# Slot lists from running counts, selected by matmul during the expert stage, in place of one-hot matrices in the attention rounds

### Which function is being tuned?

```python
flat_e = top_i.reshape(-1)                       # 8192 tokens x 8 choices
tok = jnp.arange(T * K) // K
onehot = jax.nn.one_hot(flat_e, E, dtype=jnp.int32)
pos = jnp.sum(jnp.cumsum(onehot, axis=0) * onehot, axis=-1) - 1
valid = pos < C                                  # C = 256
loc = flat_e * C + jnp.minimum(pos, C - 1)
xg = zeros.at[where(valid, loc, E * C)].set(x2[tok])[:E * C].reshape(E, C, d)
h = silu(einsum('ecd,edf->ecf', xg, w_gate)) * einsum('ecd,edf->ecf', xg, w_up)
y = einsum('ecf,efd->ecd', h, w_down)            # weighted, then added per token
```

### What does the change do?

Per round, DVE writes the choices as 0 or 1 into an array of all 64 token tiles, `chosen_all`, and adds a running count of earlier tiles, `before_all`. The list itself is made per pair of experts: one matmul turns the choices of two experts into running counts along the 128 tokens of each of the 64 tiles, and a second adds the earlier tiles' count. DVE marks which tile holds each of the 256 places, a matmul selects that tile's row of counts for each place, and DVE counts how many entries are short of the place, which is the token number in the tile. Three pairs' lists are made before the expert stage, and each later list (`g + 3`) in pair `g`: rows in its half 0, selection and list in its half 1, in banks 0 and 1. The rounds lose one trailing round, and the buffer `f_odd` of the last stage moves into the weight buffers.

```diff
@@ TensorE, attention rounds
-                    if m == 0 and live(q3):
-                        nc.tensor.matmul(pos, before_h[:, :], chosen[:, :, :], start=True, stop=False)
-                        for s in range(TILES - 1):
...
-                    if m >= 4 and live(q3):
-                        for i in range(2 * TOPK):
-                            last = nc.tensor.matmul(bank[7][:, 0:BLOCKS], hot_place[:, c % 3, i // 2, :, i % 2],
-                                                    hot_block[:, c % 3, i // 2, :, i % 2],
...
@@ TensorE, experts
+            def rows_of(n, at):
+                two = bass.ds(n * 2, 2)
+                rows = bank[at][:, 0:LROW]
+                nc.tensor.matmul(rows, chosen_all[:, two, :].rearrange("p e t -> p (e t)"), upto_h[:, :],
+                                 start=True, stop=False)
+                nc.tensor.matmul(rows, before_all[:, two, :].rearrange("p e t -> p (e t)"), ones_h[:, :],
+                                 start=False, stop=True).then_inc(S("list_rows_ps"), 1)
+            def select(n, b, at):
+                wait(pe, "list_set", 1, n, 1)
+                wait(pe, "list_read", 1, n, 1)
+                for r in range(2):
+                    part = slice(ALL_TILES * r, ALL_TILES * (r + 1))
+                    for h in range(HALVES):
+                        last = nc.tensor.matmul(bank[at[r]][:, P * h:P * (h + 1)], in_tile[part, b, P * h:P * (h + 1)],
+                                                list_rows[part, b, 2:2 + P], start=True, stop=True)
             def tokens_in(g, r):
                 wait(pe, "gathered%d" % r, 32, g, 32)
+                if r == 0 and not (isinstance(g, int) and (g == 0 or not exists(g + 2))):
+                    wait(pe, "list_read", 1, g, 3)
+                if r == 1 and not (isinstance(g, int) and (g == 0 or not exists(g + 2))):
+                    wait(pe, "listed", 1, g, 3)
...
                 for u in range(2):
+                    if u == 1 and exists(g + 3):
+                        if r == 0:
+                            rows_of(g + 3, 0)
+                        else:
+                            select(g + 3, 0, (0, 1))
@@ DVE, attention rounds
-                                nc.vector.tensor_tensor(hot[:, c % 3, :, :, :], ramp,
-                                                        by_two[:, :, None, :].to_broadcast([P, TOPK, P, 2]),
-                                                        ALU.is_equal).then_inc(S(made), 1)
...
+                            for s in range(TILES):
+                                wait(dve, "before_done", TILES, q3, s)
+                                nc.vector.tensor_tensor(before_all[:, :, bass.ds(q3 * TILES + (s + 1), 1)],
+                                                        before_all[:, :, bass.ds(q3 * TILES + s, 1)],
+                                                        chosen_all[:, :, bass.ds(q3 * TILES + s, 1)], ALU.add
+                                                        ).then_inc(S("before_done"), 1)
@@ DVE, experts
+            def in_tiles(n, b):
+                nc.vector.tensor_scalar(from_lo[:, :], ramp_h[:, :], list_ends[:, b, 0:1], None, ALU.is_ge
+                                        ).then_inc(S("list_from"), 1)
+                nc.vector.scalar_tensor_tensor(in_tile[:, b, :], ramp_h[:, :], list_ends[:, b, 1:2], from_lo[:, :],
+                                               ALU.is_lt, ALU.mult).then_inc(S("list_set"), 1)
+            def make_list(n, at):
+                wait(dve, "list_sel_ps", 1, n, 1)
+                for c in range(2 * HALVES):
+                    h = c % HALVES
+                    last = nc.vector.tensor_scalar(compared[:, c, 0:P - 1],
+                                                   bank[at[c // HALVES]][:, P * h:P * (h + 1) - 1],
+                                                   room[:, h:h + 1], None, ALU.is_ge, ALU.add,
+                                                   accum_out=list_at[:, c:c + 1])
+                last.then_inc(S("list_counted"), 1)
+                for r in range(2):
...
+                nc.vector.tensor_tensor(rows_u[:, bass.ds(n * (2 * HALVES), 2 * HALVES)], list_id[:, :],
+                                        list_dummy[:, :], ALU.add).then_inc(S("listed"), 1)
...
                     weigh(g, r)
+                    if r == 1 and exists(g + 3):
+                        in_tiles(g + 3, 0)
                     if exists(after(g, r)[0]):
                         gu_split(*after(g, r))
                     dn_split(g, r)
+                    if r == 1 and exists(g + 3):
+                        make_list(g + 3, (0, 1))
                     product(g, r)
@@ ACT, experts
+            def rows_in(n, b, at):
+                nc.scalar.activation(list_rows[:, b, 0:LROW], bank[at][:, 0:LROW], ACT.Relu, bias=cap_f, scale=-1.0)
+                nc.scalar.copy(list_ends[:, b, :], bank[at][:, 0:2]).then_inc(S("list_read"), 1)
```

More of the change, by code:

```diff
@@ L20 @@
 BF16 = mybir.dt.bfloat16
-F16 = mybir.dt.float16
-I32 = mybir.dt.int32
 U32 = mybir.dt.uint32
@@ L41 @@
 DUMMY = CAP
+ALL_TILES = TOKENS // P
+LROW = P + 1
 FINAL = 2
@@ L112, in attention_router_moe @@
         causal_h = sb("causal_h", [P, P], BF16)
-        before_h = sb("before_h", [P, P], BF16)
-        ones_h = sb("ones_h", [P, P], BF16)
-        ramp_h = sb("ramp_h", [P, P, 2], F16)
+        upto_h = sb("upto_h", [P, LROW], BF16)
+        ones_h = sb("ones_h", [P, LROW], BF16)
+        ramp_h = sb("ramp_h", [P, CAP], BF16)
         const_f = sb("const_f", [P, 5, P])
-        local_id = sb("local_id", [P, TILES])
-        slot_base = sb("slot_base", [P, TILES, E])
-        empty_row = sb("empty_row", [P, P])
+        room = const_f[:, 4, 0:2]
+        dummy_at = const_f[:, 4, 2:6]
+        tile_at_e = const_f[:, 4, 6:7]
+        cap_f = const_f[:, 4, 7:8]
+        chosen_all = sb("chosen_all", [P, E, ALL_TILES], BF16)
+        before_all = sb("before_all", [P, E, ALL_TILES], BF16)
+        list_rows = sb("list_rows", [P, 3, LROW + 1], BF16)
+        list_ends = sb("list_ends", [P, 3, 2])
+        from_lo = sb("from_lo", [P, CAP], BF16)
+        in_tile = sb("in_tile", [P, 3, CAP], BF16)
+        compared = sb("compared", [P, 2 * HALVES, P], BF16)
+        list_at = sb("list_at", [P, 2 * HALVES])
+        list_dummy = sb("list_dummy", [P, 2 * HALVES])
+        list_id = sb("list_id", [P, 2 * HALVES])
         eps_pow = sb("eps_pow", [P, TILES])
@@ L209, in attention_router_moe @@
         l_left = sb1("l_left", [P, TILES, E])
[L210 to L224, removed]
+        ramp_f = sb1("ramp_f", [P, HALVES, P])
         zeros = l_left[:, :, :].rearrange("p t e -> p (t e)")
@@ L235, in attention_router_moe @@
         h_lo = sb("h_lo", [P, 2, KF * CAP], F32R)
[L236 removed]
         bank = [ctx.enter_context(nc.psum_tensor(f"bank{i}", [P, 512], F32)) for i in range(8)]
         for name in (
[L240 to L241 removed]
+            "before_done", "list_counted", "list_from", "list_placed", "list_read", "list_rows_ps", "list_set", "list_sel_ps",
+            "listed", "added0", "added1", "bias_loaded", "c_norm_done", "c_rstd_done",
+            "c_sq_done", "c_ssq_done", "c_var_done", "chT_done", "chT_ps",
             "chosen_done", "compressed", "const_done", "const_loaded", "dn_hi_done", "dn_lo_done",
[L243 removed]
+            "dn_loaded0", "dn_loaded1", "dummy_stored", "odd_zeroed", "f_summed", "exp_done", "f_mv_done",
             "f_rstd_done", "f_shift_done", "f_stats_done", "f_var_done", "final_done", "fold_step", "fold_ps",
@@ L284, in rounds @@
         def rounds(eng, body):
-            for p in (-1, 0, 1, 2):
+            for p in (-1, 0, 1):
                 body(p)
-            with eng.Fori(3, PAIRS - 2) as p:
+            with eng.Fori(2, PAIRS - 2) as p:
                 body(p)
-            for p in (PAIRS - 2, PAIRS - 1, PAIRS, PAIRS + 1):
+            for p in (PAIRS - 2, PAIRS - 1, PAIRS):
                 body(p)
@@ L307, in experts @@
             body(1)
-            with eng.Fori(2, LAST - 1) as g:
+            with eng.Fori(2, LAST - 2) as g:
                 body(g)
-            body(LAST - 1)
-            body(LAST)
+            for g in (LAST - 2, LAST - 1, LAST):
+                body(g)
         def final_buf(i):
@@ L315, in final_buf, with odd_buf @@
             return (x_sb, x1_sb)[at // TILES][:, at % TILES:at % TILES + FINAL, :]
+        def odd_buf(i):
+            half = (w_gu[:, :, :], gu_lo[:, :, :].bitcast(F32))[i // (RING // 2)]
+            n, at = FINAL * D, i % (RING // 2)
+            return half.rearrange("p r n -> p (r n)")[:, n * at:n * (at + 1)].rearrange("p (s d) -> p s d", d=D)
         def final_rounds(eng, body):
@@ L371, in _ @@
                 load_x(0, m)
[L372 to L375, removed]
+            sp.dma_start(ramp_f[:, :, :], const[5:7, :, :].rearrange("c p n -> p c n")).then_inc(S("route_loaded"), 16)
             sp.wait_ge(S("zeros_ready"), 1)
@@ L421, in _ @@
                 load_dn(0, r)
```

(178 more changed lines are left out.)

22 lines of the change are left out of this document (6 added, 16 removed).

### What did one profiled run look like?

How to read it: one execution, slowest core, us unless ns; L and a number is a source line. 1 busy time by engine, 2 the same in 40 slices (tenths; PEclk the granted TensorE clock), 3 DMA queues, 4 the chain that set the end, 5 groups by cost and what they waited for, 6 DMA issues and landing times.

```text
span 1264.6 us, 23584 instructions
## 1 busy us (share of the span) xinstructions
PE 1031.5 (82%) x6578; PEld 866.6 (69%) x6578; DVE 876.3 (69%) x1772; ACT 707.4 (56%) x1218; POOL 841.8 (67%) x957
## 2 busy tenths in 40 slices
PE   6798998998988874599999999999999999950000
PEld 5555656666655553599999999999999999950000
DVE  2234687788677567577777777777777777727675
ACT  0255585776767655466566565565665655613333
POOL 0346577677676643377877877777888899645554
PEclk8887888989778565799999999999999999985555
DMA  8436566566546431599999999999999999969999
GB/s 278 175 115 234 172 236 230 173 222 228 187 151 221 176 137 42 173 278 286 286 287 291 285 283 289 288 283 285 288 283 291 287 287 289 239 94 396 402 404 365
DMA packets 124510, 313.46 MB, mean 248 GB/s; under 512 B 21936, under 2 KB 23472, under 8 KB 115248
## 3 DMA queue, kind: packets, MB, share of 16 engines
q1 hardware_dynamic: 95792, 241.60, 55.7%
q0 software_dynamic: 28672, 71.32, 23.1%
HBM read 208.48 MB, written 104.40 MB: 247 GB/s over the span
## 4 chain that ended last, share of the span: by engine, by line
PE 76%; POOL 6%; DVE 5%; DMA 4%; issue 4%; ACT 3%; SPq 1%; DVEq 0%; POOLq 0%; ACTq 0%
PE bank L660 29%; PE bank L674 14%; PE bank L645 5%; PE bank L628 4%; PE bank L530 4%; PE bank L599 4%; PE bank L610 2%; PE bank L609 2%; PE bank L553 2%; DMA out<-x_sb 2%; PE bank L519 2%; ACT x_sb L1164 2%; DVE y_sb L772 2%; POOL f_shift L1315 2%; PE bank L617 1%
## 5 line engine op out<-in xcount | busy, mean ns | idle before, releaser
L660 PE MATMUL bank<-xgT_hi,gu_lo 128*128 128x256 f32 x1024 | 290.5, 284 | 0.0
L660 PE MATMUL bank<-xgT_hi,gu_hi 128*128 128x256 f32 x1024 | 290.5, 284 | 0.0
L660 PE MATMUL bank<-xgT_lo,gu_hi 128*128 128x256 f32 x1024 | 290.5, 284 | 0.0
L660 PEld LDWEIGHTS bank<-xgT_lo,gu_hi 128*128 128x128 f32 x1024 | 196.9, 192 | 2.4
L660 PEld LDWEIGHTS bank<-xgT_hi,gu_lo 128*128 128x128 f32 x1024 | 196.9, 192 | 2.4
L660 PEld LDWEIGHTS bank<-xgT_hi,gu_hi 128*128 128x128 f32 x1024 | 196.9, 192 | 0.0
L1264 POOL DMA_INDIRECT xg<-token_table,rows_get x128 | 143.0, 1117 | 75.3 <-issue 44.7
L1106 ACT CAST xgT_hi<-bank 128x512 fp32r<-128x512 f32 x128 | 69.1, 590 | 177.9 <-PE bank L645 177.9
L1274 POOL DMA_INDIRECT running_sum<-x_sb,rows_put x64 | 144.9, 2264 | 30.7 <-issue 22.5
L1274 POOL DMA_INDIRECT running_sum_odd<-x_sb,rows_put x64 | 143.5, 2242 | 30.4 <-issue 20.2
L923 DVE TENSOR_TENSOR gu_lo<-w_gu,gu_hi 128x2048 fp32r<-128x2048 f32 x64 | 147.7, 2307 | 9.3 <-ACT gu_hi L1112 2.2
(11 more groups left out here) (173 smaller groups left out, 2446.2 us busy)
## 6 DMA issues: line engine op xcount, KB each, us to landing
w_gu<-w_experts SPq DMA_DIRECT2D x64, 1024.0 KB, 5.4
w_dn<-w_experts SPq DMA_DIRECT2D x64, 512.0 KB, 7.3
xT_sb<-xT SPq DMA_DIRECT2D x8, 2048.0 KB, 8.1
x_sb<-x SPq DMA_DIRECT2D x64, 256.0 KB, 3.1
running_sum_odd<-zero_rows SPq DMA_DIRECT2D x16, 1024.0 KB, 5.2
token_table<-x_sb SPq DMA_DIRECT2D x64, 256.0 KB, 2.0
running_sum<-x_sb SPq DMA_DIRECT2D x64, 256.0 KB, 2.5
x_sb<-running_sum SPq DMA_DIRECT2D x32, 512.0 KB, 8.9
```

Source lines behind the costliest of these rows:

```text
L660: last = nc.tensor.matmul(bank[2 + 4 * r + u][:, CAP * f:CAP * (f + 1)], w[:, r, at:at + P], t[:, r, k, :], start=(k == 0 and i == 0), sto ...
```

### How fast was the old version?

| what | us |
|---|---|
| median of 3 runs | 1264.36 (1263.06 to 1265.34) |
| profiled execution, its own time | 1266.75 |
| its span | 1264.6 |
| one-hot matmuls, TensorE busy (384 of them, 40 to 470 us) | 35.1 |
| one-hot builds, DVE busy (same stretch) | 35.9 + 31.8 |
| scaling of one-hot matrices, ACT busy (same stretch) | 52.2 |
| first gather issued at | 512.3 |

### What was predicted before the run?

The prediction took TensorE to bound the kernel, mostly in the attention rounds and throughout the expert stage. Rounds 0, end of rounds minus 20 and expert stage plus 48 gave plus 28, so 1292 us, range 1262 to 1318 us.

### Did it help?

The kernel now needs 5.8% more time.

The changed kernel takes 1337.8 us (median of 4 runs, 1336.32 to 1339.4) against 1263.71 us before (1261.14 to 1265.34): a ratio of 1.0581, 95% interval 1.0553 to 1.0609, so 74 us slower. The forecast was 1292 us, with 1262 to 1318.

What follows compares the result with a forecast made beforehand.

Steps and rivals of the forecast that it cites:

- The expert stage: Expert stage: DVE's list making stalls TensorE's transposes and small matmuls are added, 1.7 us over 29 pairs, plus 48 us.
- the rounds at 0 us: Attention rounds: time saved by lighter rounds is lost again to a lower granted clock, 0 us, give or take 15.
- the payback: Attention rounds: without the one-hot matmuls TensorE's granted clock drops and cancels the saving, net 0 us.
- The rival in the forecast: Attention rounds: clock stays high, each gives 5.6 us, 34 us in all, ending at 1258 us; chance of faster 0.15.
- The list work behind the rounds: End of the rounds: a shorter list chain and less DVE work in the last round, together minus 20 us.
- The stretch from the first list matmul to the first row numbers: End of the rounds: list work alone on the chain falls from 21.6 us to 6 us, minus 16.
- The further 4 us from the last round's DVE work: End of the rounds: less DVE work in the last round saves about 4 us more.
- 1.3 us of stall: Expert stage: TensorE's next transposes wait for the list read from their banks, some 1.3 us a pair.
- 0.4 us of matmuls: Expert stage: new small matmuls on TensorE add 0.4 us a pair.

### Why was the prediction wrong?

The changed kernel is 74 us slower from two causes. The expert stage grew by 56 us, about as forecast: TensorE's transposes wait there for a list that is read from their PSUM banks, and with the list read from a copy instead the kernel took 1305.5 instead of 1337.8 us. And the attention rounds, forecast at no change, grew by 8 us each in the steady part (50.3 to 58.1), mainly because eight short adds of the running count stand in a row on VectorE (DVE) at the end of every round. With those adds moved to GpSimd alone the kernel took 1301.1 us, and with 64 unread matmuls a round put back besides, 1284.3 us. The rounds are where the forecast of 1292 us missed.

1. **The step that failed: the rounds at 0 us, with the new adds inside them put at nothing.** The forecast was that the lighter rounds are paid back by the clock. The kernel before had one round without list work, 53.8 us, about 3 us longer than those after it and at a granted clock of 0.77 where the next had 0.90. The forecast took it as the model of every later round. But that round held nothing of the new list either: the forecast named the new adds only in the short stretch behind the rounds and put them at nothing inside them. Eight adds of 64 elements hold DVE for 5.6 us there (260.45 to 266.1 us in one round). The maximum and the residual of the next tile wait behind them on DVE, so TensorE rests 4.35 us. Moved to GpSimd, the adds gave back 6.9 us a round (58.1 to 51.2). Their full price may be higher, for on GpSimd they stood on the chain of waits as well, for 3.8 us a round, and no run left them out. A row for their size stood in the profile before: a bf16 add of 64 elements, once a round, took 0.46 us (median of eight).

2. **The clock: the payback itself was nearly as forecast.** With the matmuls gone and the adds on DVE a round's granted clock fell from between 0.90 and 0.93 to 0.77. With the adds on GpSimd the lighter round took 51.2 us, 0.9 us more than before, which is near the 0 of the forecast. With 64 matmuls put back that nobody reads, the round got 3.4 us shorter, 58.1 to 54.7, at 0.84, and the kernel went from 1337.8 to 1322.8 us. With the adds off DVE the same matmuls gave 51.2 to 47.8 us. So a round's change of +7.8 us (50.3 to 58.1) is +6.9 for the adds on DVE instead of GpSimd and +3.4 for the matmuls that were taken away. The remainder, -2.5, is what came of the rest of the list work that is gone (DVE, ACT, GpSimd and nine position matmuls), less what the adds cost on GpSimd; no run took it apart. The rival in the forecast, 5.6 us less per round, rested on the chain of waits in one round (252.66 to 302.79 us); in the two rounds before it the same work was 4.0 us of the chain. By the Trainium skill, page "TensorE: Matmul & The Clock Gate", Part 1, the array's clock is gated by how busy the array has been; the trace agrees, 0.77 with the lighter rounds and 0.93 with the matmuls back and the adds moved.

3. **The list work behind the rounds, forecast -20 us, came within 3 us, in part by luck.** From the centred logits of the last round (483.09 before, 516.52 after) to the first transposes of the experts it took 37.5 us before and 19.7 us after, -17.8 us. The stretch from the first list matmul to the first row numbers, forecast at -16, went from 21.6 to 4.2 us, -17.4. The further 4 us from the last round's DVE work did not come: ahead of that stretch it got 2.6 us longer (6.3 to 8.9), with seven of the adds (3.35 us) in it. The stretch behind it, from the row numbers to the transposes, got 3.0 us shorter (9.6 to 6.6), which was not in the forecast and which no run explains.

4. **The expert stage, forecast +48 us, was right in mechanism and nearly in size.** The forecast was 1.3 us of stall and 0.4 us of matmuls a pair, 1.7 us over 29 pairs. Measured were 1.14 us that a copy took off and 0.57 us that stayed, 1.71 us over 29 pairs or 49.6 us; the two small errors cancel. In the kernel with the copy ACT takes the selected rows out of the banks first, so that the transposes wait for the copy and not for the list, and TensorE was busy 400 of 400 us, where the changed kernel had 381.55. Of the other 6.4 us of the stage 4.4 stand at its start: the second expert's transposes begin at 543.25, 7.0 us after the first's, after a wait for the gathered tokens; before the change it was 2.7 us. No run took that apart.

5. **The start, +3.7 us, was not in the forecast.** The first attention matmuls now also wait for a constant (`ramp_h`) whose source is loaded behind the first tokens: DVE waits 6.33 us for that load and casts it at 24.84 us, and the matmuls start at 25.39 us. Before, DVE's last cast was at 17.24 us and the matmuls started at 21.59 us.

As a sum, the forecast had 0 - 20 + 48 = +28. The profiled spans differ by 71.1 us: +3.7 for the start, +29.7 for the rounds (26.5 for the six intervals that both traces share and 3.2 for the last rounds), -17.8 from there to the experts, +56.0 for the experts and -0.5 for the rest. Of the 43 us that the forecast lacks, 29.7 are the rounds.

### What carries over to other kernels?

Price every instruction that a change adds to a stage, also the tiny ones, and look at what stands behind them on the same engine: here eight adds of 64 elements cost at least 6.9 us a round, while 64 matmuls cost nothing and gave 3.4 us. Taking work off TensorE can lose time where it lowers the granted clock of the matmuls that stay; whether it does is soon tested by putting matmuls back that nobody reads. And look at what holds a PSUM bank: two copies of 0.4 us by an engine with room let go of two banks some 3 us earlier (788.71 instead of 791.59 us, when the list was made), and gave 32 us.

### What did the runs show of the hardware?

- A DVE add of 128x64 bf16 took 0.45 us (median of 63), while an f16 compare of 128x2048 took 1.22 us in the kernel before: 32 times the elements in 2.7 times the time. GpSimd took 0.50 us for the same add. The Trainium skill, page "VectorE: DVE Perf Modes", section "Rules for kernel authors", says of chained operations: "Minimize op *count*, not sems". No run here changed the count or took the semaphores out; the trace shows 4.7 of the 5.6 us in the eight adds themselves and 0.9 us between them.
- The first of the eight adds took 1.43 us in the steady rounds, each time beside a GpSimd add of 1.27 us that began up to 0.2 us before it. The seven adds behind the rounds, with no GpSimd instruction beside them, took 3.35 us together. That the two engines hold each other up is likely by this, but no run tested it.
- A round with 64 matmuls more was 3.4 us shorter, twice, and TensorE's busy time in it fell from 49.1 to 47.9 us (adds on DVE).
- After a rest of 4.35 us the same 512-column matmul took 0.80 us instead of 0.48 us, at a granted clock of 0.50 instead of 1.00.
